# Expert loop over longer distances: rows turned three blocks ahead, gated values two back, one copy for both, down product four back

## What was changed

Rows are transposed three blocks ahead instead of two. The gated values of block t-5 are transposed just before the rows of block t, into the same PSUM bank, and one ScalarE copy of 384 columns takes both to SBUF. The down product runs four blocks behind the gate-up. Gate-up has four PSUM banks, the silu and gated buffers have four places, and the two small columns of weights and destinations have one place for each block, so that they are addressed by a register. TensorE loads the expert's number a second time for the down product instead of keeping it in a register. The SBUF target of the copy is the second half of the buffer of answers. Eight steps are peeled ahead of the loop instead of four.

```diff
-        xbt = sb("xbt", [P, 2, D])
-        sg = sb("sg", [P, 2, I])
-        hb = sb("hb", [P, 2, I])
-        hbt = sb("hbt", [P, 2, I])
+        sg = sb("sg", [P, 4, I])
+        hb = sb("hb", [P, 4, I])
...
-        wcol = sb("wcol", [P, 4])
-        dcol = sb("dcol", [P, 4])
+        wcol = sb("wcol", [P, NB])
+        dcol = sb("dcol", [P, NB])
...
+        turned = ans[:, 1, :].rearrange("p (q n) -> p q n", q=4)
...
-        TX, GU, HT, DN = 0, 2, 4, 6
+        GU, TH, DN = 0, 4, 6
+        AHEAD = 3
+        BEHIND = AHEAD + 2
...
-            def tx(n, q):
-
-                pe.wait_ge(s.ld[q], 16 * (n // 4 + 1) if isinstance(n, int) else n * 4 + (16 - 4 * q))
-                for c in range(KC):
-                    m = pe.transpose(ps[:, TX + q % 2, c * P:(c + 1) * P], blk[:, q, c * P:(c + 1) * P], ident[:])
-                m.then_inc(s.tx, 1)
+            def turn(t, q, m=None):
+                hidden = m is None or BEHIND <= t
+                if hidden:
+                    pe.wait_ge(s.h, t - BEHIND + 1)
+                    o = pe.transpose(ps[:, TH + q % 2, D:D + P], hb[:, (q - BEHIND) % 4, :], ident[:])
+                if m is None or t < NB:
+                    pe.wait_ge(s.ld[q], 16 * (t // 4 + 1) if isinstance(t, int) else t * 4 + (16 - 4 * q))
+                    for c in range(KC):
+                        o = pe.transpose(ps[:, TH + q % 2, c * P:(c + 1) * P], blk[:, q, c * P:(c + 1) * P], ident[:])
+                o.then_inc(s.th, 1)
 
             def step(n, q, m=None):
                 j = q % 2
                 if m is None or n < NB:
                     e = pe.snap(now[j], min_val=0, max_val=E - 1)
 
-                    pe.wait_ge(s.xt, n + 1)
+
+                    pe.wait_ge(s.cp, n + 1)
                     for c in range(KC):
-                        g = mm(ps[:, GU + j, 0:2 * I], xbt[:, j, c * P:(c + 1) * P],
+                        g = mm(ps[:, GU + q, 0:2 * I], turned[:, q, c * P:(c + 1) * P],
                                wgu[:, c, bass.ds(e * (2 * I), 2 * I)], start=(c == 0), stop=(c == KC - 1))
                     g.then_inc(s.gu, 1)
                 if m is None or n + 1 < NB:
-                    pe.reg_mov(old[1 - j], now[1 - j])
-                    pe.reg_load(now[1 - j], itab[0:1, bass.ds(n + 1, 1)])
-                elif n + 1 == NB:
-                    pe.reg_mov(old[1 - j], now[1 - j])
-                if m is None or n >= 2:
+                    pe.reg_load(now[(q + 1) % 2], itab[0:1, bass.ds(n + 1, 1)])
+                if m is None or n >= 4:
                     e2 = pe.snap(old[j], min_val=0, max_val=E - 1)
 
-                    pe.wait_ge(s.hts, n - 1)
-                    positive(pe, s.y, n - 3)
-                    mm(ps[:, DN + j, 0:D], hbt[:, j, :], wdn[:, bass.ds(e2 * D, D)]).then_inc(s.d, 1)
-                if m is None or 1 <= n < NB + 1:
-
-                    pe.wait_ge(s.h, n)
-                    pe.transpose(ps[:, HT + 1 - j, 0:P], hb[:, 1 - j, :], ident[:]).then_inc(s.ht, 1)
-
-                if m is None or n + 2 < NB:
-                    tx(n + 2, (q + 2) % 4)
-
-            tx(0, 0)
-            tx(1, 1)
+                pe.wait_ge(s.cp, n + 2)
+                if m is None or n >= 4:
+                    positive(pe, s.y, n - 5)
+                    mm(ps[:, DN + j, 0:D], turned[:, (q + 1) % 4, D:D + P], wdn[:, bass.ds(e2 * D, D)]).then_inc(s.d, 1)
+                if m is None or n >= 3:
+                    pe.reg_load(old[1 - j], itab[0:1, bass.ds(n - 3, 1)])
+                if m is None or n < NB + 2:
+                    turn(n + AHEAD, (q + AHEAD) % 4, m)
+
+            for t in range(AHEAD):
+                if t == 2:
+                    pe.wait_ge(s.cp, 1)
+                turn(t, t, m=0)
...
         def act_experts(act, s):
-            def xt_copy(n, j):
-                act.wait_ge(s.tx, n + 1)
-                positive(act, s.gu, n - 1)
-                act.copy(xbt[:, j, :], ps[:, TX + j, 0:D]).then_inc(s.xt, 1)
-
-            def step(n, j, m=None):
+            def copied(t, q, m=None):
+                act.wait_ge(s.th, t + 1)
+
+                a = D if m is not None and t >= NB else 0
+                b = D if m is not None and t < BEHIND else D + P
+                act.copy(turned[:, q, a:b], ps[:, TH + q % 2, a:b]).then_inc(s.cp, 1)
+
+            def step(n, q, m=None):
                 if m is None or n < NB:
                     act.wait_ge(s.gu, n + 1)
-                    positive(act, s.h, n - 1)
-                    act.activation(sg[:, j, :], ps[:, GU + j, 0:I], ACT.Silu).then_inc(s.sg, 1)
-                if m is None or n >= 1:
-                    act.wait_ge(s.ht, n)
-                    positive(act, s.d, n - 2)
-                    act.copy(hbt[:, 1 - j, :], ps[:, HT + 1 - j, 0:P]).then_inc(s.hts, 1)
-                if m is None or n + 2 < NB:
-                    xt_copy(n + 2, j)
+                    positive(act, s.h, n - 3)
+                    act.activation(sg[:, q, :], ps[:, GU + q, 0:I], ACT.Silu).then_inc(s.sg, 1)
+                if m is not None and n >= NB:
+                    act.wait_ge(s.d, n - 4)
+                copied(n + AHEAD, (q + AHEAD) % 4, m)
...
                         in1=blk[:, q, col:col + E], op0=ALU.is_equal, op1=ALU.mult,
-                        accum_out=out_[:, q:q + 1]).then_inc(s.pick, 1)
+                        accum_out=out_[:, bass.ds(n, 1)]).then_inc(s.pick, 1)
...
                     v.wait_ge(s.sg, n + 1)
-                    positive(v, s.ht, n - 1)
+                    positive(v, s.th, n + 2)
                     v.wait_ge(s.pick, n * 2 + 2)
-                    v.scalar_tensor_tensor(out=hb[:, j, :], in0=ps[:, GU + j, I:2 * I],
-                                           scalar=wcol[:, q:q + 1], in1=sg[:, j, :],
+                    v.scalar_tensor_tensor(out=hb[:, q, :], in0=ps[:, GU + q, I:2 * I],
+                                           scalar=wcol[:, bass.ds(n, 1)], in1=sg[:, q, :],
                                            op0=ALU.mult, op1=ALU.mult).then_inc(s.h, 1)
...
-                    st.did(v.tensor_tensor(didx[:, k:k + 1], dcol[:, k:k + 1], skip[:, bass.ds(n - 2, 1)], ALU.add))
-                    v.wait_ge(s.d, n - 1)
-                    v.tensor_copy(yb[:, k, :], ps[:, DN + j, 0:D]).then_inc(s.y, 1)
+                    st.did(v.tensor_tensor(didx[:, q:q + 1], dcol[:, bass.ds(n - 4, 1)],
+                                           skip[:, bass.ds(n - 4, 1)], ALU.add))
+                    v.wait_ge(s.d, n - 3)
+                    v.tensor_copy(yb[:, q, :], ps[:, DN + j, 0:D]).then_inc(s.y, 1)
```

More of the change, by code:

```diff
@@ L211, in build @@
         two_sums = [yb[:, 2 * j:2 * j + 2, :] for j in range(2)]
-        third_sum = [red[:], sg[:].rearrange("p j i -> p (j i)")]
+        third_sum = [red[:], sg[:, 0:2, :].rearrange("p j i -> p (j i)")]
         xn = yb
@@ L309, in __init__ @@
                 self.ld = [s(f"ex_ld{q}") for q in range(4)]
-                self.tx = s("ex_tx")
-                self.xt = s("ex_xt")
+                self.th = s("ex_turned")
+                self.cp = s("ex_copied")
                 self.pick = s("ex_pick")
@@ L315, in __init__ @@
                 self.h = s("ex_h")
-                self.ht = s("ex_ht")
-                self.hts = s("ex_hts")
                 self.d = s("ex_d")
@@ L456, in body @@
                     if not peeled:
-                        sp.wait_ge(s.tx, n - 3)
+                        sp.wait_ge(s.th, n - 3)
                         sp.wait_ge(s.pick, n * 2 - 6)
@@ L501, in load_answers @@
                                  ).then_inc(s.ans[k][j], 16)
-            sp.wait_ge(x.tx, NB)
+            sp.wait_ge(x.th, NB)
             sp.wait_ge(x.pick, 2 * NB)
@@ L780, in pe_experts_run @@
             step = pe_experts(pe, s)
-            for n in range(4):
+            for n in range(8):
                 step(n, n % 4, m=0)
-            with pe.Fori(1, NB // 4 - 1) as g:
+            with pe.Fori(2, NB // 4 - 1) as g:
                 for q in range(4):
                     step(g * 4 + q, q)
-            for n in range(NB - 4, NB + 2):
+            for n in range(NB - 4, NB + 4):
                 step(n, n % 4, m=0)
@@ L1110, in act_experts @@
         def act_experts(act, s):
-            def xt_copy(n, j):
-                act.wait_ge(s.tx, n + 1)
-                positive(act, s.gu, n - 1)
-                act.copy(xbt[:, j, :], ps[:, TX + j, 0:D]).then_inc(s.xt, 1)
-            def step(n, j, m=None):
+            def copied(t, q, m=None):
[4 more added lines that the diff above has]
+            def step(n, q, m=None):
                 if m is None or n < NB:
                     act.wait_ge(s.gu, n + 1)
-                    positive(act, s.h, n - 1)
-                    act.activation(sg[:, j, :], ps[:, GU + j, 0:I], ACT.Silu).then_inc(s.sg, 1)
-                if m is None or n >= 1:
-                    act.wait_ge(s.ht, n)
-                    positive(act, s.d, n - 2)
```

(41 more changed lines are left out.)

## The program it belongs to

```python
def expert_step(acc, inp):            # scan over 32 experts
    gu, dn, c = inp                   # gu: 256 x 256, dn: 256 x 128, c: weight of each token
    g = xf @ gu[:I].T                 # I = 128
    u = xf @ gu[I:].T
    o = jax.nn.silu(g) * u @ dn.T
    return (acc + c[:, None] * o, None)
...
x = x + 0.5 * _L0_ffn_ref(_layernorm(x), ...)
x = x + _L0_attn_ref(_layernorm(x), ...)
x = x + 0.5 * _L0_ffn_ref(_layernorm(x), ...)
```

## The kernel as it stood

| | |
|---|---|
| median of 3 runs | 1603.19 us (1601.15 to 1605.63) |
| profiled execution: own time | 1603.91 us |
| profiled execution: span | 1602.1 us |
| mean granted TensorE clock | 0.907 |
| PE busy | 1371.4 us (86%) |
| DVE busy | 1066.1 us (67%) |
| ACT busy | 659.5 us (41%) |
| POOL busy | 899.7 us (56%) |
| chain that ended last, largest | PE 41%, POOL 21%, issue 17%, DMA 9% |

### Profiler output for the unedited kernel

How to read it: one execution, slowest core, us unless ns; L and a number is a source line. 1 busy time by engine, 2 the same in 40 slices (tenths; PEclk the granted TensorE clock), 3 DMA queues, 4 the chain that set the end, 5 groups by cost and what they waited for, 6 DMA issues and landing times.

```text
span 1602.1 us, 50355 instructions
## 1 busy us (share of the span) xinstructions
PE 1371.4 (86%) x9950; PEld 1153.6 (72%) x9951; DVE 1066.1 (67%) x5408; ACT 659.5 (41%) x2374; POOL 899.7 (56%) x955
## 2 busy tenths in 40 slices
PE   6777661999999999687899999971999999999895
PEld 5666551888888888464477777751888888888785
DVE  5676553777777777344457788874677777777586
ACT  2433320555555555000176667740555555555110
POOL 3777775566656666000005667676466556566586
PEclk8867765999999999899799899975999999999998
DMA  9953333555555554585003333333555555554699
GB/s 322 404 204 129 129 127 123 172 179 175 174 177 178 174 177 119 196 260 173 0 9 113 125 128 142 124 141 127 160 180 176 179 171 177 171 176 143 216 311 313
DMA packets 156138, 275.42 MB, mean 172 GB/s; under 512 B 29094, under 2 KB 108475, under 8 KB 156096
## 3 DMA queue, kind: packets, MB, share of 16 engines
q1 hardware_dynamic: 112000, 157.39, 32.0%
q0 software_dynamic: 39936, 113.33, 19.2%
q10 hardware_dynamic: 4160, 4.19, 0.8%
HBM read 147.90 MB, written 135.27 MB: 177 GB/s over the span
## 4 chain that ended last, share of the span: by engine, by line
PE 41%; POOL 21%; issue 17%; DMA 9%; DVE 7%; ACT 3%; POOLq 1%; DVEq 0%; SPq 0%; ACTq 0%
PE ps L640 35%; POOL answers L608 10%; POOL dispatch_rows L566 9%; DMA ans<-answers 7%; PE ps L741 3%; PE ps L770 2%; POOL dispatch_rows L592 1%; ACT ans L1208 1%; DVE yb L1602 1%; DVE stats L1282 1%; DMA dispatch_rows<-blk,idx 1%; DVE smax L1689 1%; POOL xres L622 1%; ACT xnt L1073 1%; PE ps L647 1%
## 5 line engine op out<-in xcount | busy, mean ns | idle before, releaser
L608 POOL DMA_INDIRECT answers<-yb,didx x448 | 440.3, 983 | 316.4 <-issue 237.7
L640 PE MATMUL ps<-wgu,xbt 128*128 x1792 | 463.8, 382 | 0.0
L592 POOL DMA_INDIRECT dispatch_rows<-blk,idx x192 | 189.9, 989 | 276.2 <-issue 257.2
L640 PEld LDWEIGHTS ps<-wgu,xbt 128*128 128x128 f32 x1792 | 307.4, 192 | 23.5
L1505 DVE SCALAR_TENSOR_TENSOR hb<-ps,wcol,sg 128x128 f32<-128x128 f32 x448 | 157.1, 351 | 169.9 <-ACT sg L1120 111.0
L640 PE MATMUL ps<-wdn,hbt 128*128 x896 | 267.2, 380 | 1.8 <-ACT hbt L1124 1.8
L566 POOL DMA_INDIRECT dispatch_rows<-blk,idx x192 | 186.8, 973 | 79.8 <-issue 56.7
L1493 DVE SCALAR_TENSOR_TENSOR picked<-iota_e,etab,blk 128x32 f32<-128x32 f32 x896 | 190.1, 249 | 61.6 <-DMA blk<-dispatch_rows 32.1
L1120 ACT ACTIVATE sg<-ps 128x128 f32<-128x128 f32 x448 | 124.2, 277 | 234.9 <-PE ps L640 234.9
L741 PE MATMUL ps<-ident,blk 128*128 128x128 f32 x896 | 172.8, 275 | 34.5 <-DMA blk<-dispatch_rows 34.5
L1114 ACT COPY xbt<-ps 128x256 f32<-128x256 f32 x448 | 168.0, 375 | 70.0 <-PE ps L741 69.9
(11 more groups left out here) (192 smaller groups left out, 2036.8 us busy)
## 6 DMA issues: line engine op xcount, KB each, us to landing
blk<-dispatch_rows SPq DMA_DIRECT2D x448, 160.0 KB
ans<-answers SPq DMA_DIRECT2D x64, 512.0 KB, 3.8
ans<-answers SPq DMA_DIRECT2D x64, 256.0 KB, 4.0
wgu<-in_gate_up SPq DMA_DIRECT2D x32, 256.0 KB
answers<-yb,didx POOLq DMA_INDIRECT x448
dispatch_rows<-blk,idx POOLq DMA_INDIRECT x384, 2.5
dispatch_rows<-padt SPq DMA_DIRECT2D x32, 160.0 KB
wdn<-in_down SPq DMA_DIRECT2D x16, 256.0 KB
```

What stands on the lines that cost most here:

```text
L592: pool.indirect_dma_start(out=rows_dram, out_offset=bass.IndirectOffsetOnAxis(ap=idx[:, q, k:k + 1], axis=0), in_=rows[:, q, :], in_offset ...
L608: pool.indirect_dma_start(out=answers_dram, out_offset=bass.IndirectOffsetOnAxis(ap=didx[:, q:q + 1], axis=0), in_=yb[:, q, :], in_offset= ...
L640: return nc.tensor.matmul(out_, lhs, rhs, start=start, stop=stop)
```

## A guess before measuring

TensorE was taken to bound the expert loop, 448 blocks making 726 us of the 1603. Looser waits earn 0, the start adds 2 us, the drain 0: 1603.2 + 2 = about 1605 us, range 1598 to 1626.

## Measured

New time over old: 1.0776, so slower.

| | before | after |
|---|---|---|
| median, 8 runs each | 1601.94 us (1598.3 to 1605.63) | 1726.84 us (1721.27 to 1730.81) |
| ratio after to before | | 1.0776, 95% interval 1.0756 to 1.0796 |
| span of the profiled execution | 1602.1 us | 1727.2 us |
| mean granted TensorE clock | 0.907 | 0.913 |
| PE busy | 1371.4 us | 1472.9 us |

A forecast was written before the change was run, and what follows sets the result against it.

The forecast's parts named there:

- TensorE bounds the loop, and looser distances earn nothing: Expert loop, both passes: TensorE busy 50.00 us of 50, 1.62 us a block; nobody waits, so the gain is 0.
- VectorE's slack hides its register-addressed operands: Gated products in the expert loop: VectorE's idle 0.37 us a block should hide the added register-addressed operands.
- The start costs 1.1 us in each pass, the drain nothing: Pass ends: three blocks turned before the first gate-up instead of two, about 1.1 us a pass; drain overlapped better, 0.
- The second register load sticks out by nothing, or by some 0.05 us a block: Behind the 0.43 us down product: taken as hidden; each 0.01 us sticking out costs 4.5 us, 0.05 gives 1627 us.

## Review

### Why the prediction missed: the second register load was priced at nothing

The forecast was no change, 1605 us with a range up to 1626; measured were 1726.84 us, 7.8% more than before. The main cause is the second load of the expert's number from SBUF into a TensorE register in each step. With that load alone replaced by a register move, and all the rest of the change kept, the kernel took 1605.27 us. With that load alone put in place of the register move of the kernel before, it took 1693.85 us beside 1603.68.

**TensorE bounds the loop, and looser distances earn nothing.** This held. Without the second load, the longer distances, the shared bank, the single copy and the four gate-up banks give 1.0017 times the time before (1.0002 to 1.0032), and a block of 1.62 us as before. ScalarE's busy time fell from 659.5 to 621.3 us and bought nothing.

**VectorE's slack hides its register-addressed operands.** It held: with the second load taken out and the operands kept, VectorE idled 79.3 us ahead of 203 gated products, 0.39 us a block where it was 0.37, and the kernel took 1.6 us more than before. (In the changed kernel the 0.70 us a block come from the slower TensorE.)

**The start costs 1.1 us in each pass, the drain nothing.** The start's size was right: from the first transposes of rows to the first gate-up it now takes 2.76 us (276.30 to 279.06) where it took 1.58, 1.18 more. Its reason was not, and that is luck: the third block's transposes were priced like the second's, which waited 0.42 us for their rows, but they waited 0.53 us for ScalarE's first copy. The drain was priced a little low. With the load taken out, TensorE's first pass ran 369.7 us from its first to its last matmul, and 367.7 before, so start and drain together cost about 2 us a pass in the profiled executions; the medians show 1.6 us in all.

**The second register load sticks out by nothing, or by some 0.05 us a block.** This is the step that failed. It went into the sum as 0 and came out as 0.28 us a block. The mechanism was named as the strongest way to a slower end, but even 0.05 was more than five times too small, and it was put as a matter of cover: 0.43 us of matmuls of the down product against 0.86 of the gate-up. The runs speak for the total of a step's instructions as the main limit. Moved behind the gate-up, the load still left the kernel 102.8 us over before, of 123.2. With the second load reading one fixed place, which needs no address arithmetic, 81.2 us stayed. Given a third load, the kernel lost another 0.38 us a block.

An estimate from these runs, as averages over all 448 blocks: of the changed block's 1.90 us a load takes 0.38 and its address arithmetic 0.09; so all else in a step's instruction stream takes about 1.43 us, which fits under 1.62 us of matmuls with some 0.19 to spare. The second load and its arithmetic need 0.47, and 0.28 sticks out. That the shares add up in this way is worked out, not checked: each was fitted from one run, and the moved load, which should have changed nothing by such a sum, gave back 0.05 us a block.

The load itself is measured: the trace has 448 second loads with a median of 303 ns, and the one that starts at 402.9 us ends 0.05 us before the next weight load starts (403.25), which had idled until then. The rest of the 0.38 must lie between instructions; no row shows it. The loads are no longer in the changed kernel than before it (303 against 307 ns), so they didn't slow each other down; there are twice as many. The trace of the kernel before had those 307 ns, and with them the second load could have been given a size above nothing.

The page Perfetto Trace Analysis of the Trainium skill, in its section Sequencer Loop, says that the sequencer pushes engine instructions into a queue but executes control instructions itself. The traces fit this, if the queue runs empty while the sequencer executes a load: weight loads wait for "issue", that is, for no other engine, for 85.2 us in 300, where before they waited 0.2 us in 330.

What misled was the row of busy time. TensorE busy for 50.00 us of 50, with no idle time noted, says that the array is slower than its instruction stream, not by how much. The same reading still gives 97% busy in the kernel that is 7.8% slower, because the modelled length of matmuls grows where they start further apart (gate-up's mean 382 ns before, 398 ns after). The number of matmuls in the stretch, 278 then 233, is what tells.

The last peeled steps, with both loads, and the loop's first three still run at 1.63 us. The trace shows two reasons, though not the share of each: the peeled second loads have no row of address arithmetic, and the sequencer starts out ahead of the array and loses that lead. In the last peeled step the load behind the gate-up starts at 289.2 us, 1.2 us before the array begins that gate-up (290.46); in the fifth step of the loop it starts at 299.6, 0.4 us after it (299.21), and there the first idle time shows.

Left open: the extra 0.08 us a block that the second load costs in the changed kernel over the old one, and the 0.05 us a block that its place is worth. The drain's cost isn't settled either: with the start it is about 2 us a pass by the traces and 1.6 us for both passes by the medians, whose interval reaches from 0.3 to 5.1 us.

### What to carry to other kernels

When a loop's engine is fully busy, its instruction stream can be a second resource with a limit close by: count the register loads and the address arithmetic of a step, look up their rows in the trace before adding one (307 ns a load here), and keep a value in a register over several steps (the move hid under the matmuls here) rather than load it again. A busy share near 100% is no measure of the distance to that limit; compare starts of the same matmul from block to block, and look at what the weight loads wait for. Longer distances between stages were worth nothing here, where the bounding engine waited for nobody.

### What the runs showed of the hardware

- A load from SBUF into a TensorE register cost about 0.38 us where nothing hid it (third load: 297.2 us over before, against 124.9 with two, over 448 blocks; one run). Its own row lasted 303 ns in the median and 293 at the least.
- The page DMA: Bandwidth & Descriptors of the Trainium skill, section Latency and other measured facts, gives a floor of about 600 ns for a `tensor_load`. The rows named TENSOR_LOAD, which read a number from SBUF here, last 303 ns in the median, so the measurement is below that floor, and it decides.
- One register-relative address was worth about 0.09 us a block (1684.85 us with a fixed address, one run, against 1726.84); its row lasts 42 to 46 ns.
- The loop's branch on TensorE's sequencer lasted 208 ns in the median, once in four blocks; before the change, at 210 ns, TensorE and its weight loads had no idle time around it (402 to 410 us).
- A shortage of instructions shows first as idle time of the weight loads and as longer modelled matmuls; only with three loads does the matmul row itself show much of it (35.4 us in 300, against 7.8 and 12.3 in the two orders with two).
